# A graph transformer layer with a new order of work on every engine

## The edit

- Scores are made for two graphs at a time, in four banks. Those of graphs 0 and 1 of the next group are made at the end of a trip, those of graphs 2 and 3 after the up projection.
- The trip is cut elsewhere: it begins with the up projection of the group before and ends with q, k, scores and values of the next group and the transposes for the next up projection.
- The down products of a graph are one block of 24 matmuls, one block for each of the four attention steps, and the probabilities of graph j+1 are transposed before the projection of graph j.
- ScalarE computes each gelu chunk once, after the exps of graphs 0 and 1. GpSimd rounds it to the high part; VectorE takes the remainder as before. All eight float32 chunks have a place of their own, which the staged MLP weights share.
- VectorE takes the maxima of graph 2 between the seventh and the eighth low part, ahead of its copy of graph 0's transposed probabilities.
- Banks are dealt out anew: the probabilities' transposes, the attention product with the output projection, and the down products have banks of their own while attention runs.

```diff
             def scores(i, pair):
-                if j == 0:
+                if pair == 0:
                     wait(pe, qk_ok, i * 4 + 4)
                 else:
-                    wait(pe, max_ok, i * G * KC + j * KC)
...
+                    wait(pe, max_ok, i * G * KC + 2 * KC)
+                for j in (2 * pair, 2 * pair + 1):
+                    rows = slice(j * P, (j + 1) * P)
+                    for c in range(KC):
+                        for r in range(R):
+                            part = slice(r * D, (r + 1) * D)
+                            at = (j % 2) * KC * P + c * P
+                            last = pe.matmul(ps[:, SCORE_BANKS[pair][r], at:at + P], qT[part, c, rows], kT[part, c, rows],
+                                             start=True, stop=True)
+                last.then_inc(pe_score, 1)
...
# TensorE, one trip
-                q_k(i, (0,))
                 if with_mlp:
-                    project(m, G - 1)
-                q_k(i, (1, 2, 3))
-                values(i, (0, 1))
-                scores(i, 0)
-                values(i, (2, 3))
-                if with_mlp:
-                    mlp_transpose(m, i * 2 + 2)
+                    mlp_up(i, m)
+                    wait(pe, h_ok, m * FC + 4)
                 scores(i, 1)
                 if with_mlp:
-                    mlp_up(m, i * 2 + 2, i * G * KC + 2 * KC)
+                    wait(pe, h_ok, m * FC + 6)
                 transpose_probs(i, 0)
                 down(0)
                 attend(i, 0)
-                scores(i, 2)
-                down(1)
                 transpose_probs(i, 1)
                 project(i, 0)
-                down(2, 0)
+                down(1)
                 attend(i, 1)
-                scores(i, 3)
                 transpose_probs(i, 2)
                 project(i, 1)
-                down(2, 1)
+                down(2)
                 attend(i, 2)
-                down(3, 0)
-                transpose_probs(i, 3, (0,))
+                transpose_probs(i, 3)
                 project(i, 2)
                 if with_next:
                     transpose_x(i + 1)
-                transpose_probs(i, 3, (1,))
-                down(3, 1)
+                down(3)
                 attend(i, 3)
+                if with_next:
+                    q_k(i + 1, (0,))
+                project(i, 3)
+                if with_next:
+                    q_k(i + 1, (1, 2, 3))
+                    values(i + 1, (0,))
+                    scores(i + 1, 0)
+                    mlp_transpose(i)
+                    values(i + 1, (1, 2, 3))
...
# ScalarE, gelus
-                    act.activation(h_f32[:, f % 4, nodes], ps[:, up_bank(f, half), nodes], ACT.Gelu,
-                                   bias=ff_bias[:, f:f + 1])
-                    act.activation(h_hi[:, f, nodes], ps[:, up_bank(f, half), nodes], ACT.Gelu,
-                                   bias=ff_bias[:, f:f + 1]).then_inc(h_hi_ok, 1)
+                    act.activation(h_f32[:, f, nodes], ps[:, bank, nodes], ACT.Gelu,
+                                   bias=ff_bias[:, f:f + 1]).then_inc(h_ok, 1)
# ScalarE, one trip
-                q_k(i)
-                values(i)
-                if with_mlp:
-                    copy_T(i - 1, x2T_hi, TA, pe_x2T, x2T_hi_ok)
                 exps(i, 0)
+                exps(i, 1)
                 if with_mlp:
                     gelus(i - 1)
-                    probs_T(i, 0)
-                    exps(i, 1, (0,))
-                    attn_hi(i, 0)
-                    exps(i, 1, (1,))
...
+                probs_T(i, 0)
+                exps(i, 2, (0,))
+                attn_hi(i, 0)
+                exps(i, 2, (1,))
...
+                    q_k(i + 1)
+                    values(i + 1, (0,))
+                    copy_T(i, x2T_hi, X2T, pe_x2T, x2T_hi_ok)
+                    values(i + 1, (1, 2))
# VectorE, one trip
                 maxima(i, 0)
                 if with_mlp:
-                    lo_T(m, x2T_lo, x2T_hi, TA, x2T_hi_ok, x2T_lo_ok)
+                    lo_T(m, x2T_lo, x2T_hi, X2T, x2T_hi_ok, x2T_lo_ok)
+                last_value(i)
                 maxima(i, 1)
-                for c in range(KC):
-                    inverse(i, 0, c)
+                inverse(i, 0, 0)
+                inverse(i, 0, 1)
                 if with_next:
                     for j in range(G):
                         ln1_stats(i + 1, j)
+                inverse(i, 1, 0)
+                if with_next:
+                    rsqrt_var(0, i + 1, 0)
+                    rsqrt_var(0, i + 1, 1)
+                inverse(i, 1, 1)
+                if with_next:
+                    rsqrt_var(0, i + 1, 2)
+                    rsqrt_var(0, i + 1, 3)
                 if with_mlp:
-                    gelu_lo(m, meanwhile)
+                    gelu_lo(m, range(FC - 1))
+                maxima(i, 2)
+                if with_mlp:
+                    gelu_lo(m, (FC - 1,))
                 probs_T(i, 0)
+                maxima(i, 3, (0,))
                 end(0)
-                if with_mlp:
-                    inverse(i, 1, 0)
                 attn_lo(i, 0)
+                inverse(i, 2, 0)
+                maxima(i, 3, (1,))
...
+                residual(i, 3)
+                if with_next:
+                    for part in range(RS_PARTS):
+                        rsqrt_var(1, i, part)
+                    x2_hat_b(i)
# GpSimd
+            def hidden_hi(m, half=None):
+                nodes = nodes_of(half)
+                for f in range(FC):
+                    hold(h_ok, done_before(m, FC, half) + (f + 1))
+                    nc.gpsimd.tensor_copy(h_hi[:, f, nodes], h_f32[:, f, nodes]).then_inc(h_hi_ok, 1)
...
                 normalise(i, 0)
-                if not with_mlp:
-                    normalise(i, 1)
+                normalise(i, 1)
+                if with_mlp:
+                    hidden_hi(i - 1)
                 if with_next:
                     ln1(i + 1)
-                if with_mlp:
-                    normalise(i, 1)
                 normalise(i, 2)
```

More of the change, by code:

```diff
@@ L36 @@
 BANK_COLS = 512
-TA, TB, WA, WB = 4, 5, 6, 7
+ATT = 7
+DOWN = 6
+PT = 0
 XT = 2
-UP_BANKS = (WA, WB, TA, TB, 0, 1, 2, 3)
-V_BANKS = (TA, TB, WA, WB)
-LAST_BANKS = (WA, WB, TA, TB)
+X2T = 4
+QK_BANKS = (5, 0, 1, 2)
+V_BANKS = (6, 7, 6, 7)
+SCORE_BANKS = ((0, 1, 2, 3), (2, 3, 4, 5))
+UP_BANKS = (6, 7, 4, 5, 0, 1, 6, 7)
+LAST_UP_BANKS = (6, 7, 4, 5, 0, 1, 2, 3)
+LAST_BANKS = (6, 7, 4, 5)
 def wait(eng, sem, value):
@@ L187, in graph_layer @@
         rs_step = [sem(f"rs_step{n}") for n in (1, 2)]
[L189 to L190 removed]
+        prob_n_ok, x_hat_ok, x_res_ok, x2_res_ok, x2_hat_a_ok, mask_ok, h_hi_ok = (
+            sem(n) for n in ("prob_n_ok", "x_hat_ok", "x_res_ok", "x2_res_ok", "x2_hat_a_ok", "mask_ok", "h_hi_ok"))
         pool_passed, dve_passed = sem("pool_passed"), sem("dve_passed")
@@ L290, in values, with scores @@
                               for k in range(KC)]).then_inc(pe_v, 1)
-            def scores(i, j):
-                if j == 0:
+            def scores(i, pair):
+                if pair == 0:
                     wait(pe, qk_ok, i * 4 + 4)
                 else:
-                    wait(pe, max_ok, i * G * KC + j * KC)
-                    if j == 2:
-                        wait(pe, h_hi_ok, i * FC)
-                rows = slice(j * P, (j + 1) * P)
-                for c in range(KC):
[L302 to L318, removed]
+                    wait(pe, max_ok, i * G * KC + 2 * KC)
@@ L324, in attend @@
             def attend(i, j):
+                if j == 0:
+                    wait(pe, v_ok, i * 3 + 3)
+                    wait(pe, v3_ok, i + 1)
+                else:
+                    wait(pe, x2_ok, i * G + j)
                 wait(pe, pT_a_ok, i * G + (j + 1))
@@ L330, in attend @@
                         h = c * R + r
-                        last = pe.matmul(ps[r * D:(r + 1) * D, TA, c * P:(c + 1) * P], v_sb[:, j, h * D:(h + 1) * D],
+                        last = pe.matmul(ps[r * D:(r + 1) * D, ATT, c * P:(c + 1) * P], v_sb[:, j, h * D:(h + 1) * D],
                                          pT[:, h, :], start=True, stop=True)
@@ L338, in project, with mlp_transpose @@
                 wait(pe, oT_lo_ok, i * G + (j + 1))
[L339 to L345, removed]
+                split_mm(ps[:, ATT, 0:H], [(oT_hi[:, k, :], oT_lo[:, k, :], w_hi[:, 3, k, :], w_lo[:, 3, k, :])
+                                           for k in range(KC)]).then_inc(pe_wo, 1)
+            def mlp_transpose(m, half=None):
                 if half != 1:
@@ L350, in mlp_transpose, with mlp_up, last_mlp_up @@
                 if half == 1:
-                    wait(pe, h_hi_ok, m * FC + 4)
-                transpose_group(x2_hat, TA, pe_x2T, graphs_of(half))
-            def mlp_up(m, v_read, scores_read, half=None):
+                    wait(pe, h_ok, m * FC + 4)
+                transpose_group(x2_hat, X2T, pe_x2T, graphs_of(half))
```

(166 more changed lines are left out.)

138 lines of the change are left out of this document (63 added, 75 removed).

## What the kernel has to compute

```python
nx = _layernorm(x, ln1_g, ln1_b)
q = (nx @ Wq + bq).reshape(B, S, HEADS, HEAD_DIM)          # k and v alike
scores = jnp.einsum('bqhd,bkhd->bhqk', q, k) / np.sqrt(HEAD_DIM)
scores = jnp.where(adj_mask[:, None, :, :], scores, NEG)
attn = jax.nn.softmax(scores, axis=-1)
out = jnp.einsum('bhqk,bkhd->bqhd', attn, v).reshape(B, S, H)
x = x + (out @ Wo + bo)
nx = _layernorm(x, ln2_g, ln2_b)
return x + (jax.nn.gelu(nx @ W1 + b1, approximate=False) @ W2 + b2)
```

## The kernel as it stood

| | |
|---|---|
| time, median of 3 | 799.96 us (798.52 to 800.63) |
| span of the profiled execution | 799.0 us |
| TensorE matmul busy | 752.3 us, 94% |
| TensorE weight load busy | 663.1 us, 83% |
| VectorE busy | 587.5 us, 74% |
| ScalarE busy | 546.8 us, 68% |
| GpSimd busy | 315.8 us, 40% |

### Profiler output for the unedited kernel

The page is one execution under the profiler, slowest core; times in us unless marked ns, Lnnn a source line. Parts: engine busy times, 40 slices in busy tenths (PEclk is TensorE's granted clock), DMA queues, the critical chain, the costliest instruction groups (busy, mean ns, idle before and its releaser), DMA issues.

```text
span 799.0 us, 20549 instructions
## 1 busy us (share of the span) xinstructions
PE 752.3 (94%) x6380; PEld 663.1 (83%) x6380; DVE 587.5 (74%) x2539; ACT 546.8 (68%) x1628; POOL 315.8 (40%) x380
## 2 busy tenths in 40 slices
PE   3958999999999999999999999999999999999988
PEld 3847888888888888888888888888888888888878
DVE  5476878777786877777787777778777777876673
ACT  3534958768495876849587684948668594866853
POOL 2334452534445353444535244453524445352220
PEclk9858999999999999999999999999999999999989
DMA  6101001010100101010000101000010101000000
GB/s 197 35 1 31 9 21 30 20 36 13 43 7 21 29 20 36 13 43 7 22 27 20 36 13 43 7 28 21 20 36 13 43 7 32 17 20 9 14 14 27
DMA packets 31763, 21.49 MB, mean 27 GB/s; under 512 B 12800, under 2 KB 31488, under 8 KB 31744
## 3 DMA queue, kind: packets, MB, share of 16 engines
q1 hardware_dynamic: 28656, 21.11, 8.5%
q10 hardware_dynamic: 3088, 0.14, 0.3%
HBM read 12.86 MB, written 8.39 MB: 27 GB/s over the span
## 4 chain that ended last, share of the span: by engine, by line
PE 52%; issue 15%; DVE 12%; ACT 10%; POOL 9%; DMA 1%; DVEq 0%; ACTq 0%; POOLq 0%
PE ps L251 25%; PE ps L394 11%; ACT prob L544 7%; PE ps L321 5%; POOL x_hat L902 5%; POOL prob_n L921 4%; PE ps L331 3%; DVE st L634 3%; PE ps L258 3%; PE ps L304 1%; PE ps L413 1%; DMA g2c<-in_L_gnn_ln_g 1%; DVE rstd L662 1%; DVE rs_a L661 1%; DVE rs_a L660 1%
## 5 line engine op out<-in xcount | busy, mean ns | idle before, releaser
L921 POOL TENSOR_TENSOR prob_n<-prob,inv_sum 128x512 f32<-128x512 f32 x128 | 131.8, 1041 | 255.7 <-DVE inv_sum L697 255.7
L544 ACT ACTIVATE prob<-masked,neg_max 128x128 f32<-128x128 f32 x512 | 198.9, 392 | 6.9 <-DVE neg_max L690 6.8
L394 PE MATMUL ps<-w_hi,h_hi 128*128 128x256 f32 x480 | 141.2, 294 | 0.0
L394 PE MATMUL ps<-w_lo,h_hi 128*128 128x256 f32 x480 | 135.6, 282 | 0.0
L394 PE MATMUL ps<-w_hi,h_lo 128*128 128x256 f32 x480 | 135.4, 282 | 0.0
L686 DVE CUSTOM_DVE_ANT_0 masked<-ps,mask 128x128 f32<-128x128 f32 x512 | 117.1, 285 | 5.0 <-issue 3.6
L731 DVE TENSOR_TENSOR h_lo<-h_f,h_hi 128x512 fp32r<-128x512 f32 (+1 forms) x136 | 91.6, 684 | 22.9 <-ACT h_hi L567 16.0
L251 PE MATMUL ps<-x2T_hi,w_hi 128*128 128x512 f32 (+1 forms) x272 | 105.1, 388 | 1.7 <-ACT x2T_hi L523 0.7
L251 PE MATMUL ps<-x2T_hi,w_lo 128*128 128x512 f32 (+1 forms) x272 | 103.3, 382 | 0.0
L902 POOL TENSOR_SCALAR x_hat<-x_in,neg_mu,rstd 128x256 f32<-128x256 f32 x62 | 59.7, 973 | 104.1 <-DVE rstd L662 104.1
L565 ACT ACTIVATE h_f<-ps,ff_bias 128x512 f32<-128x512 f32 (+1 forms) x136 | 95.7, 704 | 4.7 <-PE ps L251 4.6
(11 more groups left out here) (92 smaller groups left out, 1649.8 us busy)
## 6 DMA issues: line engine op xcount, KB each, us to landing
x_in<-in_x SPq DMA_DIRECT2D x16, 512.0 KB, 3.6
out<-y_out SPq DMA_DIRECT2D x64, 128.0 KB, 1.7
adj_in<-in_adj SPq DMA_DIRECT2D x16, 64.0 KB, 3.2
stage_b<-in_L_gnn_W SPq DMA_DIRECT2D x1, 1024.0 KB, 10.2
stage_c<-in_L_gnn_W SPq DMA_DIRECT2D x1, 1024.0 KB, 12.0
stage_a<-in_L_gnn_Wq SPq DMA_DIRECT2D x1, 256.0 KB, 5.5
stage_a<-in_L_gnn_Wk SPq DMA_DIRECT2D x1, 256.0 KB, 5.8
stage_a<-in_L_gnn_Wv SPq DMA_DIRECT2D x1, 256.0 KB, 6.3
```

The source lines that it names most:

```text
L394: last = pe.matmul(ps[:, WB, 0:H], *passes[n], start=(n == 0), stop=(n == 3 * FC - 1))
L544: last = act.activation(prob[:, j % 2, h, :], masked[:, j % 2, h, :], ACT.Exp, bias=neg_max[:, j % 2, h:h + 1], accum_out=row_sum[:, j % 2 ...
L921: nc.gpsimd.tensor_tensor(prob_n[:, j % 2, hs, :], prob[:, j % 2, hs, :], inv_sum[:, j % 2, hs].unsqueeze(2).broadcast_to([P, R, S]), ALU. ...
```

## Forecast, written ahead of the run

TensorE, busy 94% of the span, was taken as the bound. Per group, +1.85 us stall, -0.8 other waits, -0.4 fewer turns and +0.2 new waits gave +0.85, times 14 +12 us: 811 us, range 791 to 828.

## Measured

The edit cost 8.8% of the run time.

The changed kernel takes 871.1 us (866.5 to 872.1) against 799.2 us: a ratio of 1.088, 95% interval 1.086 to 1.091. It is slower, as forecast, but by 72 us and not by 12, and outside the range.

A forecast was written before the change was run, and what follows sets the result against it.

The forecast's parts named there:

- the place, the engine and the sign: At each group's first attention product, TensorE waits longer for VectorE, making the kernel slower; chance of slower 0.65.
- 1.1 us of waits a trip to give back: TensorE's named waits in the repeated middle, 6.7 + 4.7 + 3.2 us over 633 us: at most 1.1 us a group.
- ScalarE's saved gelu: One of two gelus a chunk taken from ScalarE; claimed to have been off the path.
- VectorE's maxima of graph 2's masked scores: Between the seventh and eighth low part, they add 117.1 / 64 = 1.8 us to VectorE before the first attention product.
- the term for GpSimd: GpSimd starts eight roundings only after four normalisations of 1.04 us; VectorE trails it by up to 2 us more.
- The stall: TensorE's wait for VectorE at the first attention product: 1.2 to 3.2 us, 2.1 at the middle, against 0.25 before.
- what the rest brings: Per group, apart from the first attention product's stall: -0.8 for other waits, -0.4 for fewer turns, +0.2 for new waits.
- waits that vanish: TensorE's other waits, covered by probability transposes ahead of each projection and earlier maxima: -0.8 us a group.
- fewer turns: TensorE changes less often between kinds of matmul: an estimated 0.3 to 0.5 us a group, entered as -0.4.
- new waits: TensorE waits around the paired scores at the group's end: +0.2 us a group.

## Review

### Why the prediction was wrong in size

**The main cause.** GpSimd's rounding of the gelu chunks slows VectorE, which stands last in front of TensorE at the first attention product of each trip: VectorE has to take the low parts (float32 gelu less rounded gelu) that the down product ahead of it needs. With the rounding left out but for 8 of 512 columns, and every order kept, the kernel took 810.0 us and not 871.1: 61 of the 72 us lost. The trace shows how, in a trip: seven low parts take 6.15 us with the rounding and 4.22 without (1.9 us), the three small operations of four columns ahead of them, Newton steps of the layer norm, 0.52 instead of 0.16 us each (1.1 us), and the wait that this lengthens drops TensorE's clock to half for some 3 us (0.9 us). That is 3.9 us a trip, as much as the trip itself changes (51.5 against 47.6 us), and over 15 trips 59 us. The new order is not needed for it: put into the old order by itself, the rounding on GpSimd slowed the low parts from 0.72 to 0.84 us and cost 22 us of 799. In the new order it costs nearly three times as much. There ScalarE's gelus come in one run, so that the eight roundings do too and lie side by side with five of the low parts; in the old order, in the trip looked at, three of the eight low parts met one, and GpSimd had pauses of 0.5 to 2.0 us ahead of each of its last three roundings. That this makes the difference is read from the traces and was not tried by itself.

**Right: the place, the engine and the sign.** The prediction said that TensorE bounds the kernel and has only 1.1 us of waits a trip to give back, that ScalarE's saved gelu was off the path, and that a stall grows at the first attention product, behind VectorE. The trip grew from 46.5 to 51.5 us, and TensorE waits there for VectorE's low parts.

**Right: the maxima.** VectorE's maxima of graph 2's masked scores were charged at 1.8 us between the seventh and the eighth low part; they stand there for 2.1 us, and TensorE's last wait is 2.1 us. With the maxima put behind the attention product that wait went, but one of 1.9 us came up at the second projection, behind the maxima of graph 3, and the time fell by 6.5 us only. What a good place would give stays open.

**Wrong: the term for GpSimd.** The prediction had GpSimd's rounding as a supplier that comes late, with VectorE trailing it by up to 2 us. VectorE did not wait for it: GpSimd started its roundings 1.9 us ahead of VectorE's first low part. The rounding acted as a neighbour that holds VectorE up, and the durations of VectorE's operations were carried over from a trace in which GpSimd was mostly idle at that time. The stall was put at 1.2 to 3.2 us, 2.1 at the middle. 5.3 us after the up projection TensorE could have started the attention product, and it started after 9.9: 4.6 us. With the rounding left out it started after 6.9, a stall of 1.6 us, so the 2.1 would have done for a VectorE that nobody holds up.

The Trainium skill has this as a rule, in "SBUF — State Buffer", section "Who interferes with whom": a VectorE instruction with two inputs in SBUF contends with a GpSimd instruction that reads SBUF, and one with at most one such input, outside the two-port modes, does not. The traces agree for the low part, with two SBUF inputs, and for the maxima, with scores in PSUM, which took 0.28 us in every run. The same section of the Trainium skill has the second instruction blocked until the first ends, and the traces agree with that too. All five slow small operations of the trip shown end within 0.03 us of the end of a GpSimd operation that ran when they started (342.67 + 0.89 = 343.56 against 342.47 + 1.08 = 343.55, for one). Where both engines had an unbroken run they took turns: a low part and a rounding every 1.02 us, where the two alone take 0.60 + 0.56 = 1.16, so that 0.14 us of a turn overlaps. For one of the small operations the traces don't say which clause holds: `half_bits` reads one tensor of SBUF, and took 0.90 us beside a normalisation; no run here shows in which mode it ran.

**Missing: the clock.** No term was given for what a long wait costs after its end. After it, at a granted clock of 0.5 to 0.6, the first attention product takes 1.08 us and not 0.64, and from its start through the projection pass 3.6 us and not 2.7. With 16 useless matmuls in the wait the clock stayed at 1.00 and the time was 852.9 us, 18 us less than 871.1. "TensorE: Matmul & The Clock Gate", Part 1, in the Trainium skill says that the clock is gated by how busy TensorE has just been; these runs agree. The length of one wait does not settle it: in the changed kernel the clock falls in every trip, behind two waits of 0.4 us and one of 2.1; a wait of 1.3 us, in the kernel without the rounding, brought it down in two of fourteen trips, and one of 1.9 us, in the kernel with the maxima moved, in four.

**Too large: what the rest brings.** The prediction gave 0.8 us a trip for waits that vanish and 0.4 for fewer turns, less 0.2 for new waits, so 1.0 in all. It was 0.3: the trip grew by 5.0 us, of which 4.35 are stall (4.6 less the 0.25 that stood there before) and 0.9 clock. In the kernel without the rounding the trip grew by 1.05 us, with 1.35 more stall, so 0.3 again. Its 810.0 us lie next to the 811 that were forecast, but by luck: its stall was 0.5 us smaller than the 2.1 and the rest brought 0.7 us less than the 1.0.

### What to carry to other kernels

Work moved to an idle GpSimd is not free for VectorE: before moving it, look at which VectorE operations with two SBUF inputs will run beside it, chains of small ones too, and whether VectorE is the last to arrive at the engine that sets the pace. A mean duration can hide two speeds, here 1.02 us for a low part that takes turns with GpSimd and 0.60 for one that does not. A stall of the pacing engine should be priced with what may follow it, for here each stall of 4.6 us brought some 3 us at half clock, which cost 0.9. And when an operation is moved out of a chain, follow the chain on to its next meeting point: moving the maxima only moved the wait.

### What was not expected of the hardware

- Operations of VectorE on 4 columns, 0.16 to 0.17 us alone, took 0.52 us beside GpSimd's rounding and up to 0.90 us beside its normalisation: they ended with the GpSimd operation that they met.
- Who loses is not fixed. In the old order, a low part that met one rounding took 1.11 us, 0.42 more than alone, and the rounding its 0.62. In the new order low parts and roundings took turns and both lost, to 1.02 us from start to start. The first operation of GpSimd's layer norm, 128x256, came into a run of low parts and lost alone: it took 2.02 us with the rounding in (2.04 with it left out) where the next takes 0.56, while the two low parts behind it took 0.68 us as without GpSimd. A casting copy and a multiplication by one on GpSimd did the same harm (871.1 and 871.6 us).
- 16 matmuls of no use, put into a wait, made the kernel 18 us faster.
